# The gate-vector products move 64 columns, copies of the same two

### What is the reference?

```python
feat_proj = jnp.einsum('bnh,oh->bno', feats, fc_w) + fc_b
q = jnp.einsum('bnh,oh->bno', feat_proj, q_w) + q_b
k = jnp.einsum('bnh,oh->bno', feat_proj, k_w) + k_b
logits = q + jnp.swapaxes(k, 2, 1)
```

### Which lines change?

The moving operand of the 12 gate products becomes a view of the same two columns repeated 32 times, so 64 columns move. Their outputs take 64 columns of the PSUM bank each, 384 in all, and VectorE reads the first copy of each.

```diff
+GW = 64
@@ pe_gates
             for f in range(2):
+                first = f * (KT + 1) * GW
                 for m in range(KT):
                     for t in range(KT):
-                        nc.tensor.matmul(o[:, 8 * f + 2 * m:8 * f + 2 * m + 2], fc_raw[:, f, t, m * P:(m + 1) * P],
-                                         qkw[:, f, t, :], start=(t == 0), stop=(t == KT - 1))
+                        nc.tensor.matmul(o[:, first + m * GW:first + (m + 1) * GW], fc_raw[:, f, t, m * P:(m + 1) * P],
+                                         qkw[:, f, t, :].unsqueeze(1).broadcast_to([P, GW // 2, 2]),
+                                         start=(t == 0), stop=(t == KT - 1))
                 for t in range(KT):
-                    mm = nc.tensor.matmul(o[:, 8 * f + 4:8 * f + 6], bcol[:, B_FC[f], t:t + 1].broadcast_to([P, P]),
-                                          qkw[:, f, t, :], start=(t == 0), stop=(t == KT - 1))
+                    mm = nc.tensor.matmul(o[:, first + KT * GW:first + (KT + 1) * GW],
+                                          bcol[:, B_FC[f], t:t + 1].broadcast_to([P, P]),
+                                          qkw[:, f, t, :].unsqueeze(1).broadcast_to([P, GW // 2, 2]),
+                                          start=(t == 0), stop=(t == KT - 1))
@@ dve_gates
-            o = B[:, b, :]
+            gate_columns = B[:, b, 0:2 * (KT + 1) * GW].rearrange("p (f m r c) -> p f m r c", f=2, m=KT + 1, c=2)
             for f in range(2):
-                raw_gate = o[:, 8 * f:8 * f + 4].rearrange("p (m c) -> p m c", c=2)
+                raw_gate = gate_columns[:, f, 0:KT, 0, :]
...
-            kq = o[:, 0:16].rearrange("p (f c) -> p f c", f=2)[:, :, 4:6]
+            kq = gate_columns[:, :, KT, 0, :]
```

### What did one profiled run look like?

The page is one execution under the profiler, slowest core; times in us unless marked ns, Lnnn a source line. Parts: engine busy times, 40 slices in busy tenths (PEclk is TensorE's granted clock), DMA queues, the critical chain, the costliest instruction groups (busy, mean ns, idle before and its releaser), DMA issues. The chain is left out here.

```text
span 142.2 us, 4279 instructions; the slowest of 8 cores (138.6 to 142.2 us)
## 1 busy us (share of the span) xinstructions
PE 126.4 (89%) x1692; PEld 107.3 (75%) x1692; DVE 82.3 (58%) x173; ACT 89.7 (63%) x211; POOL 84.8 (60%) x100
## 2 busy tenths in 40 slices
PE   6369989999999999799996999799999999897882
PEld 2079979889969878599884997589887877774750
DVE  0052641717777286664378653976278367869873
ACT  3064529387029919796976886668735926698870
POOL 1023568979965896569861588657940894592200
PEclk9999999999689999999999999999999999999999
DMA  4999994000000000000000000000000000000034
GB/s 90 216 305 299 324 323 168 5 0 5 0 0 7 2 7 0 0 0 5 0 5 0 0 5 0 5 2 0 5 5 0 0 7 0 0 5 0 34 116 148
DMA packets 2275, 7.43 MB, mean 52 GB/s; under 512 B 208, under 2 KB 1232, under 8 KB 2000
## 3 DMA queue, kind: packets, MB, share of 16 engines
q1 hardware_dynamic: 2256, 7.17, 16.4%
HBM read 6.12 MB, written 1.05 MB: 50 GB/s over the span
## 5 line engine op out<-in xcount | busy, mean ns | idle before, releaser
L1372 POOL TENSOR_TENSOR E<-E,edge 128x512 f32<-128x512 f32 x32 | 40.5, 1283 | 14.8 <-ACT E L799 14.6
L1078 DVE TENSOR_REDUCE SC<-SC 128x16 f32<-128x2048 f32 x8 | 18.4, 2299 | 8.0 <-PE SC L367 8.0
L238 PE MATMUL B<-w_hi,XH 128*128 128x258 f32 (+1 forms) x64 | 19.2, 300 | 0.1
L239 PE MATMUL B<-w_lo,XH 128*128 128x258 f32 (+1 forms) x64 | 18.1, 283 | 0.0
L240 PE MATMUL B<-w_hi,XL 128*128 128x258 f32 (+1 forms) x64 | 18.0, 282 | 0.0
L1345 POOL TENSOR_TENSOR w_lo<-raw,w_hi 128x512 fp32r<-128x512 f32 x7 | 8.3, 1185 | 12.6 <-ACT w_hi L738 12.6
L254 PE MATMUL B<-XH,w_hi 128*128 128x256 f32 x64 | 12.1, 315 | 3.7 <-ACT w_hi L738 3.4
L254 PEld LDWEIGHTS B<-XH,w_hi 128*128 128x128 f32 x64 | 9.4, 206 | 5.3 <-ACT XH L747 4.3
L238 PEld LDWEIGHTS B<-w_hi,XH 128*128 128x128 f32 x64 | 12.1, 189 | 1.3 <-issue 0.7
L799 ACT ACTIVATE E<-SC,node 128x512 f32<-128x512 f32 x16 | 10.8, 693 | 3.0 <-PE SC L395 2.9
L239 PEld LDWEIGHTS B<-w_lo,XH 128*128 128x128 f32 x64 | 12.2, 190 | 0.0
(11 more groups left out here) (119 smaller groups left out, 311.8 us busy)
## 6 DMA issues: line engine op xcount, KB each, us to landing
raw<-in_raw SPq DMA_DIRECT2D x2, 1024.0 KB, 17.1
raw<-in_raw SPq DMA_DIRECT2D x2, 512.0 KB, 13.8
raw<-in_raw SPq DMA_DIRECT2D x1, 896.0 KB, 12.0
raw<-in_raw SPq DMA_DIRECT2D x1, 768.0 KB, 17.8
out<-raw SPq DMA_DIRECT2D x3, 256.0 KB, 2.2
raw<-in_raw SPq DMA_DIRECT2D x1, 640.0 KB, 9.2
raw<-in_raw SPq DMA_DIRECT2D x1, 597.5 KB, 6.2
out<-raw SPq DMA_DIRECT2D x2, 128.0 KB, 1.8
```

The lines of the kernel that those rows point to most:

```text
L238: nc.tensor.matmul(o, l_hi, r_hi, start=start, stop=False)
L239: nc.tensor.matmul(o, l_hi, r_lo, start=False, stop=False)
L1078: nc.vector.tensor_reduce(SC[:, 0, 0:R4 * JM].rearrange("p (r c) -> p r c", c=JM), SC[:, :, :].rearrange("p r (c n) -> p r c n", c=JM), AX ...
L1372: nc.gpsimd.tensor_tensor(e, e, edge[:, f, g, :].unsqueeze(1).broadcast_to([P, 2 * KT, N]), ALU.mult)\
```

### What were the times without the change?

| what | value |
|---|---|
| time, median of 3 runs (lowest to highest) | 143.2 us (142.73 to 143.38) |
| the profiled execution's own time | 143.94 us |
| its span on the slowest core, core 3 | 142.2 us |
| spans of the 8 cores | 138.6 to 142.2 us |
| TensorE busy (1692 matmul records) | 126.4 us (89%) |
| VectorE, ScalarE, GpSimd busy | 82.3, 89.7, 84.8 us |
| mean granted TensorE clock by core | 0.975 to 0.996 |

### What happened to the run time?

Run time went down by 0.51%.

| | before | after |
|---|---|---|
| time, median (12 executions each) | 143.18 us | 142.59 us |
| lowest to highest | 142.73 to 143.94 us | 142.07 to 155.4 us |
| profiled execution: its time, span of the slowest core | 143.94, 142.2 us | 142.74, 141.0 us |
| spans of the 8 cores | 138.6 to 142.2 us | 137.9 to 141.0 us |

The 155.4 us is one execution in which two cores of a die had a mean granted clock of only 0.83 and 0.81; without it the median is 142.49 us. The ratio of after to before, without it, is 0.9949, with a 95% interval of 0.9926 to 0.9972. That is 0.7 us saved (143.2 x 0.0051), and the interval runs from 0.4 to 1.1 us.

The account below looks back on a forecast made before the run. The prediction took TensorE to bound the kernel, busy for 126.4 of 142.2 us. Its terms summed as 143.2 + 0.0 - 1.0 = 142.2 us, with a range of 141.2 to 143.6 us.

Parts of the forecast that it names:

- The cost: At the 24 passes of the gate products, moving 64 columns fits under the 111 ns weight-load pace: 0 us added.
- The strong rival: At the gate products, columns do not overlap loads and the clock still falls: 144.6 us; slower by over 0.5%: chance 0.11.
- The mechanism: Behind the gate products, 64 moved columns keep the array busy enough that the clock holds on most cores: 1.0 us saved.
- The rival that the row-tiled products nearby cause the falls on their own: Row-tiled products around the gates cause the fall, so time stays 143.2 us; within 0.5%: chance 0.33.
- the price: Of 1.7 us of work lost behind core 3's gate products, about 1.0 us reached the end, the rest later idle time.
- the lost 1.7 us: Work lost on core 3 behind the gate products, from about 3.4 us at the 1.2 GHz level.
- the forecast term of 1.0 us: Saving subtracted from 143.2 us for the clock holding behind the gate products; core 3 ended 1.0 us behind core 6.
- a cap on the gain: At the kernel's end, core 6, without a fall, ends only 1.0 us sooner, which limits the gain.

### Why was the prediction right, and which step of it was wrong?

**The cost, forecast as zero, was right.** The 12 gate products, recorded as 24 passes, took 2.66 us with 2 columns moved and 2.72 us with 64. The weight loads fill the stage (2.98 of 3.00 us before, on core 3), and the columns pass in their shadow. The strong rival, that the columns come on top and the time goes to 144.6 us, did not happen. By the Trainium skill (TensorE: Matmul & The Clock Gate, section LDWEIGHTS (loading the stationary operand)) a load of 128 columns takes 128 / 1.2, an estimate of 107 ns; the traces are near it with 111 to 113 ns a pass.

**The mechanism, that moved columns hold TensorE's clock, was right, and it is the main cause of the 0.7 us saved (143.18 to 142.49 us).** Before, the clock fell from 2.4 to 1.2 GHz behind these products on 5 of 8 cores of the profiled execution; after, on none. With only the new layout and two columns moved it fell on 4 of 8 and the time was that of before (143.34 beside 143.48 us); with 8 columns on 6 of 8 (143.55 beside 143.51 us); with 32 on none (142.80 beside 143.48 us). With the stage cut in two by the scores of pair 2 it fell on 8 of 8 when two columns were moved (145.15 us) and on none when 64 were (142.90 us). The mean clock over all cores and all comparable executions says the same beyond the profiled ones: 0.984 before, 0.985 with the layout alone, 0.984 with 8 columns, 0.991 with 32, 0.995 after. That mean also counts falls elsewhere, some of them before 12 us, so it is weaker evidence than the profiled cores. It also does not show that no core falls any more: in the two slowest of the comparable executions after (143.5 and 143.38 us) the last core has a mean clock of 0.973, and where its clock was low is not on record. The rival that the row-tiled products nearby cause the falls on their own is out: they are unchanged, and no core fell with 64 columns.

TensorE did not idle ahead of these falls: on core 3 it was recorded busy for 5.00 of 5 and 3.00 of 3 us before. The Trainium skill (TensorE: Matmul & The Clock Gate, section HAM oscillation — how this bites in real kernels) tells of falls in gaps in which TensorE waits for data. The traces here show falls behind a stage without any gap, so a full row of busy time is no assurance of the clock.

**The step that failed is the price: "of the lost 1.7 us about 1.0 us reached the end, the rest went into later idle time".** It was read from the ends of two cores, 142.2 us for the one that fell and 141.2 us for the one that did not, without a look at where they started: the second began its gate products 0.35 us later. From that start to the end the two differ by 1.35 us. Over the three profiled kernels with 2 or 8 columns, the median from stage to end is 110.17 us on the 15 cores that fell and 108.55 us on the 9 that did not, 1.6 us. Part of that spread belongs to the output transfers behind TensorE's last product, which took 2.7 to 3.7 us. Up to that last product the 15 cores take 106.9 to 107.1 us and the 9 take 105.4 to 105.5 us: one fall costs 1.5 us, on every core alike. With the stage run twice, the whole 2.7 us that this adds arrived there on all eight cores. There is no later slack to speak of.

**Why then only 0.7 us.** The kernel's time is that of the last core, and undoing a fall helps only as far as the next core's end. In each of the three profiled executions the core that ended last had fallen, but late cores that had not fallen ended only 1.0, 0.4 and 1.6 us before it. Of the 24 core records with 2 or 8 columns, 13 of the 15 that began the stage before 31.2 us fell, and 2 of the 9 that began later. A fall on an early core mostly uses up its lead. In the three profiled executions the end would have been 1.0, 0.4 and about 1.2 us earlier without falls (the latest start plus 108.3 to 108.8 us, against the span that was measured), 0.9 us on average, and the measured gain is 0.7 us with an interval of 0.4 to 1.1 us. The spans of all comparable executions agree: from before to after the mean core ends 1.2 us sooner (140.4 to 139.1 us) and the last core 0.9 us (141.8 to 140.9 us), though these two sets were not taken side by side. So the forecast term of 1.0 us lies inside what was measured partly by luck. It was the distance to core 6, which had not fallen and ends at 141.2 us; as a cap on the gain of that one execution this was sound, as the price of a fall it was too low by 0.5 us, and other executions have other distances. Why late cores fall less often is not settled.

### What carries over to other kernels?

In this kernel a stage whose time is set by weight loads hid 62 more columns a product for 0.06 us in all, and in a row of products with hardly a column each those columns can be worth having: look at the granted clock behind such stages, core by core, before counting on the busy share. On several cores, price a change on the core that ends last, and compare cores from a common point in the program rather than by their ends, and up to TensorE's last product apart from the output transfers. A delay that only early cores suffer costs little.

### What did the runs show of the hardware that was not expected?

- The clock of TensorE fell from 2.4 to 1.2 GHz with no idle time on TensorE ahead of it, behind 2.66 us of fp32 products with two columns each, and came back after about 3.4 us (four microseconds at 0.57 on core 3 before).
- Putting the scores, 32 products in 1.1 us that use 32 rows of the array each, between two halves of those products with a wait of 0.45 us ahead of them, made falls more common in the profiled execution, 8 of 8 cores instead of 5, kept the low clock for nearly seven microseconds on four cores, and made the kernel 1.1% slower than before. Moving 64 columns in the same order removed the falls.
- One stream of work moved as 2 columns or as 64 behind 128x128 weight loads takes 2.66 or 2.72 us.
- The cores of one launch began the same stage up to 3.3 us apart (29.60 to 32.87 us); the first fp32r product, which waits for loaded weights, started 5.86 to 8.20 us into the span.
- Behind TensorE's last product the output took 2.7 to 3.7 us. With the stage run twice, the issue of the next to last output transfer took SyncE 0.34 us on five cores and 1.3 to 1.4 us on three, and from the start of the stage to the end of the span these three took 0.8 us more.
